# Edge preparation inside the kv table's steps, zeros of the dense matrix on GpSimd's queue, four banks in the node stage

## The diff under test

Weights and x are loaded before the edges. One edge group is prepared after each of the table's steps 0 to 6, the cell numbers after step 7, and two quads are matched and summed in each of the steps 9 to 48; the steps are unrolled on TensorE, VectorE and SyncE. To make room, x's transposes and the q, k, v products have one bank each where they had two. All 91 blocks of zeros are written by GpSimd's queue from the moment the weights are there, 14 KB per row from a zeroed row buffer, where ScalarE's transfers wrote pieces of 2 KB; VectorE waits for them before attention. `a_tab` is laid out so that a block's row is 14 KB in one piece, for the convolutions' loads as well. Scatters begin at batch 2. In the node stage, tiles go to four banks and VectorE's loop over pairs is unrolled.

```diff
-ZG = 5
-ZB = 2
-SB = 18
+QSTEP = 9
+SB = 2
...
-    a_blocks = a_tab.rearrange("(b n p f) a -> b p n (f a)", b=NBLK, n=KB, p=P)
+    a_flat = a_tab.rearrange("(b p f) a -> b p (f a)", b=NBLK, p=P)
+    a_chunks = a_tab.rearrange("(c p n f) a -> c p n (f a)", c=NCH, p=P, n=NT)
...
-        def key_quads(g):
-            step = -(-QUADS // (EG - 1))
-            return (min(QUADS, step * (g - 1)), min(QUADS, step * g))
+        def key_quads(n):
+            q = 2 * (n - QSTEP)
+            return (q, q + 1) if 0 <= q < QUADS else ()
...
+                for o_, i_ in wloads:
+                    sp.dma_start(o_, i_).then_inc(weights_in, 16)
+                sp.dma_start(xr[:, 0:NF, :], x[0:NF * P, :].rearrange("(i p) f -> p i f", p=P)).then_inc(x_in, 16)
+                sp.dma_start(xr[0:NR, NF, :], x[NF * P:N, :]).then_inc(x_in, 16)
                 for o_, i_ in loads:
                     sp.dma_start(o_, i_).then_inc(edges_in, 16)
...
-            steps_by_pairs(sp, 0, NT, save)
+            for n in range(NT):
+                save(n, n // 2, n % 2, n < 2)
+                if 1 <= n <= EG:
+                    save_edges(n - 1)
...
-                sp.dma_start(abuf[B % NBUF][:, :, 0:dcols(c)],
-                             a_blocks[c * (NT // KB) + b % (NT // KB), :, :, 0:dcols(c)]).then_inc(a_in[B % NBUF], 16)
+                n0 = b % (NT // KB) * KB
+                sp.dma_start(abuf[B % NBUF], a_chunks[c, :, n0:n0 + KB, :]).then_inc(a_in[B % NBUF], 16)
...
+            pool.wait_ge(zero_set, 1)
+            pool.wait_ge(weights_in, 16 * len(wloads))
+            for b in range(NBLK):
+                G.dma_start(a_flat[b, :, :], hd[:, 0:KB * 512]).then_inc(a_zeroed, 16)
             pool.wait_ge(tabs_complete, 1)
...
-                if par == 1:
-                    act.dma_start(a_blocks[ZG * EG + i, :, :, :], zeros).then_inc(a_zeroed, 16)
+                if 1 <= n <= EG:
+                    edge_columns(n - 1)
...
+            def table(n, par):
+                qs = key_quads(n)
+                if n + 2 < NT:
+                    turn(n + 2, par)
+                if key_quads(n - 1):
+                    sum_keys(key_quads(n - 1)[1])
+                if qs:
+                    turn_keys(qs[0])
+                if n + 1 < NT:
+                    project(n + 1, 1 - par)
+                if qs:
+                    sum_keys(qs[0])
+                    turn_keys(qs[1])
                 relate(n, par)
-            steps_by_pairs(pe, 0, NT - 3, table)
...
+                if 1 <= n <= EG:
+                    turn_edges(n - 1)
+            for n in range(NT):
+                table(n, n % 2)
...
-                if n >= 2:
-                    pe.wait_ge(y_sum, 8 * (n // 2 - 1) + 6 + n % 2 + 1)
-                M.matmul(bank[4 + n % 2][:, :], acc[:, n * P:(n + 1) * P], wa[:, :, :].rearrange("p t f -> p (t f)"),
+                if n >= 4:
+                    pe.wait_ge(y_sum, 8 * (n // 2 - 2) + 6 + n % 2 + 1)
+                M.matmul(bank[4 + n % 4][:, :], acc[:, n * P:(n + 1) * P], wa[:, :, :].rearrange("p t f -> p (t f)"),
...
+            def table(n, par):
+                qs = key_quads(n)
+                if n + 2 < NT:
+                    mask_x(n + 2, par)
+                if qs:
+                    match_keys(qs[0])
+                    if qs[0]:
+                        add_totals(qs[0] - 1)
+                    match_keys(qs[1])
+                    add_totals(qs[0])
+                copy_tab(n, n // 2, par)
+                if n < EG:
+                    edge_group(n)
+                if n == EG:
+                    cells()
...
             dve.wait_ge(tabs_complete, 1)
+            dve.wait_ge(a_zeroed, 16 * NBLK)
             V.memset(exw[:, :, :], 0.0).then_inc(exw_zero, 1)
...
-            with dve.Fori(0, NT // 2) as i:
+            for i in range(NT // 2):
                 y_rows(i, (0, 1))
             y_rows(NT // 2, (0,))
```

More of the change, by code:

```diff
@@ L96, in groups_before @@
     def groups_before(d):
-        return max(0, min(GQ, (d - LEAD) // PACE + 1)) if d >= LEAD else 0
+        return max(0, min(GQ, int((d - LEAD) / PACE) + 1)) if d >= LEAD else 0
     kv_tab = nc.dram_tensor("kv_tab", (N * R, 2 * D), F32, kind="Internal").ap()
@@ L170, in gnn @@
         bst = nodes[:, NT * (H + 1):NT * (H + 1) + NT * 6].rearrange("p (n s) -> p n s", s=6)
-        zero = nodes[:, 0:512]
         cell = sb("cell", [P, T1], I32)
         tot = sb("tot", [P, T1])
-        low9 = sb("low9", [P, 1], I32)
+        low = sb("low", [P, 2], I32)
         shf = sb("shf", [P, NT])
@@ L226, in gnn @@
             sem(n) for n in ("key_ready", "key_turned", "eq_ready", "tot_done", "base_turned", "tot_ready", "cell_ready"))
+        tot_added = sem("tot_added")
         zero_set, a_zeroed, cells_saved = (sem(n) for n in ("zero_set", "a_zeroed", "cells_saved"))
@@ L321, in gnn @@
         QUADS = T1 // GRP
-        def key_quads(g):
-            step = -(-QUADS // (EG - 1))
-            return (min(QUADS, step * (g - 1)), min(QUADS, step * g))
+        def key_quads(n):
+            q = 2 * (n - QSTEP)
+            return (q, q + 1) if 0 <= q < QUADS else ()
+        assert QUADS % 2 == 0 and EG + 2 <= QSTEP and QSTEP + QUADS // 2 <= NT
         block = ctx.enter_context(nc.Block())
@@ L339, in _, with save_edges @@
             with nc.allow_non_contiguous_dma(reason="short columns"):
+                for o_, i_ in wloads:
+                    sp.dma_start(o_, i_).then_inc(weights_in, 16)
+                sp.dma_start(xr[:, 0:NF, :], x[0:NF * P, :].rearrange("(i p) f -> p i f", p=P)).then_inc(x_in, 16)
+                sp.dma_start(xr[0:NR, NF, :], x[NF * P:N, :]).then_inc(x_in, 16)
                 for o_, i_ in loads:
                     sp.dma_start(o_, i_).then_inc(edges_in, 16)
[L342 to L348, removed]
+            def save_edges(g):
                 n = min(P, ET - g * P)
@@ L453, in _ @@
                             pattern=[[1, H], [0, DH]], channel_multiplier=-1).then_inc(consts_ready, 1)
-            G.iota(low9[:], [[0, 1]], base=511, channel_multiplier=0).then_inc(consts_ready, 1)
+            link.inc(G.iota(low[:, 0:1], [[0, 1]], base=511, channel_multiplier=0))
+            G.iota(low[:, 1:2], [[0, 1]], base=127, channel_multiplier=0).then_inc(consts_ready, 1)
             link.link(G.affine_select(out=tsel[:, :], in_=tsel[:, :], compare_op=ALU.is_ge, fill=0.0, base=0,
@@ L513, in _, with edge_columns @@
             al = Links(act, act_link)
[L514 to L522, removed]
+            def edge_columns(g):
                 n = min(P, ET - g * P)
@@ L525, in _ @@
                 S.activation(earr[:, :, g * P:g * P + n],
-                             bank[g % 2][:, :].rearrange("p (k t) -> p k t", k=4)[:, :, 0:n], ACT.Copy)\
+                             bank[7][:, :].rearrange("p (k t) -> p k t", k=4)[:, :, 0:n], ACT.Copy)\
                  .then_inc(edge_cols, 1)
@@ L535, in copy_xT @@
                     act.wait_ge(qkv_done, n - 1)
-                S.activation(xT[:, par, :, :], bank[par][:, :].rearrange("p (t f) -> p t f", t=T), ACT.Copy)\
+                S.activation(xT[:, par, :, :], bank[0][:, :].rearrange("p (t f) -> p t f", t=T), ACT.Copy)\
                  .then_inc(xT_ready, 1)
@@ L543, in copy_qkv @@
                     act.wait_ge(q_saved[par], 16 * i)
-                S.activation(qkv[:, par, :, :], bank[2 + par][:, 0:3 * D].rearrange("p (k f) -> p k f", k=3), ACT.Copy)\
+                S.activation(qkv[:, par, :, :], bank[2][:, 0:3 * D].rearrange("p (k f) -> p k f", k=3), ACT.Copy)\
                  .then_inc(qkv_ready, 1)
@@ L553, in copy_tab @@
                  .then_inc(kv_copied, 1)
-            act.wait_ge(edge_cols, EG)
             copy_xT(0, 0)
@@ L617, in _ @@
             act.wait_ge(consts_ready, 7)
+            act.wait_ge(edge_cols, EG)
             act.wait_ge(exw_zero, 1)
@@ L622, in attend @@
                 al.at((TPB + NG) * (b - 1) + NG + 2)
-                first = ZG * EG + (NT - 3) // 2 + ZB * (b - 1)
-                zero_blocks(first, max(first, min(NBLK, first + ZB)))
                 if not (isinstance(b, int) and b == NB - 1):
@@ L704, in _, with turn_edges @@
             pe.wait_ge(consts_ready, 7)
+            def turn_edges(g):
+                n = min(P, ET - g * P)
+                pe.wait_ge(edge_rows, g + 1)
+                if g:
+                    pe.wait_ge(edge_cols, g)
+                if g * P < T1:
+                    M.transpose(bank[1][:, g * P:g * P + n], ro[0:n, g % 2, 3, 0:1].to_broadcast([n, P]), ident[0:n, 0:n])\
+                     .then_inc(base_turned, 1)
+                for k, a in enumerate((ro[0:n, g % 2, 0, :], ro[0:n, g % 2, 1, :], ef[0:n, g % 2, 3, :], ewi[0:n, g, :])):
+                    last = M.transpose(bank[7][:, k * P:k * P + n], a, ident[0:n, 0:n])
+                last.then_inc(edge_turned, 1)
             def turn_keys(q):
                 pe.wait_ge(key_ready, GRP * q // P + 1)
```

(140 more changed lines are left out.)

## The program it belongs to

```python
# attention layer (8 heads of 16): k, q, v by node type, kw and m by edge type
k, q, v = (typed_linear(x, W, ntype) for W in (Wk, Wq, Wv))
a   = (typed_rel(k[src], rel_att, etype) * q[dst]).sum(-1) * rel_pri.T[etype] / sqrt(16)
ex  = exp(a - segment_max(a, dst)[dst])
h   = segment_sum(typed_rel(v[src], rel_msg, etype) * ex / segment_sum(ex, dst)[dst], dst)
h   = typed_linear(h, Wa, ntype)                  # the node stage
x   = layernorm(x + layernorm(x + gate * h + (1 - gate) * x) * gamma + beta)
# three convolutions: edges (src, dst, ew) and a loop of weight 1 at each node
deg = segment_sum(ew, dst) + 1
for W, b, g, be in convs:
    h = batch_norm(segment_sum((h @ W)[src] * dinv[src] * ew * dinv[dst], dst) + b) * g + be   # relu after the first two
x   = layernorm(x + h)
```

## Where the time went without the edit

| what | value |
|---|---|
| time, median of 3 (range) | 5624.51 us (5620.31 to 5637.23) |
| profiled execution: its time, its span | 5629.28 us, 5627.5 us |
| busy in the span | PE 3858.2 us, POOL 2591.3, DVE 2362.1, ACT 899.4 |
| transfers over the span | 1032.91 MB, mean 184 GB/s |
| VectorE's first edge cast, its last quad match | 46.95 us, 287.47 us |
| SyncE issues the small weights, then x | 42.83 to 89.42 us, 89.42 to 106 us |
| VectorE masks the first x tile for the table | 311.73 us |
| table's steps by VectorE's first copy of a step | 323.33, 329.77, 336.36 us |
| scatters (L465) | 320, 314.7 us busy, 100.2 us idle between them |
| last batch's index copy; node stage's last bn_stats | 2603.60 us; 3113.04 us |
| convolutions, 3200 to 5600 us | PE busy 2124.47 us of 2400, granted clock 0.89 to 0.99 |

### Its profile

How to read it: one execution, slowest core, us unless ns; L and a number is a source line. 1 busy time by engine, 2 the same in 40 slices (tenths; PEclk the granted TensorE clock), 3 DMA queues, 4 the chain that set the end, 5 groups by cost and what they waited for, 6 DMA issues and landing times. The chain is left out here.

```text
span 5627.5 us, 60889 instructions
## 1 busy us (share of the span) xinstructions
PE 3858.2 (69%) x16302; PEld 2643.8 (47%) x16302; DVE 2362.1 (42%) x7679; ACT 899.4 (16%) x2048; POOL 2591.3 (46%) x2705
## 2 busy tenths in 40 slices
PE   4978555555555555554025599998799996999992
PEld 4966455554444444444022354554445544545551
DVE  1332255554444444444015455333454335453335
ACT  0012144433333333333000300000000000000001
POOL 0000234445454544445740166666366664666662
PEclk9999766666566656566556799999899997999996
DMA  9646566663333333333000488877688885888871
GB/s 321 238 176 258 209 224 207 206 207 107 91 96 94 93 97 91 96 91 94 1 1 0 143 276 268 280 267 249 195 281 272 267 279 172 276 271 274 272 264 38
DMA packets 642231, 1032.91 MB, mean 184 GB/s; under 512 B 77907, under 2 KB 269064, under 8 KB 642034
## 3 DMA queue, kind: packets, MB, share of 16 engines
q1 hardware_dynamic: 459714, 653.61, 35.0%
q0 software_dynamic: 99328, 210.05, 12.3%
q10 hardware_dynamic: 82992, 166.99, 8.2%
HBM read 801.72 MB, written 228.66 MB: 183 GB/s over the span
## 5 line engine op out<-in xcount | busy, mean ns | idle before, releaser
L506 POOL DMA_INDIRECT stage<-h_tab,earr x1536 | 1453.4, 946 | 1085.6 <-issue 430.0
L975 PE MATMUL bank<-arena,xr 128*128 128x512 f32 (+1 forms) x3822 | 1722.6, 595 | 36.5 <-issue 25.0
L483 POOL DMA_INDIRECT arena<-kv_tab,idxr x832 | 807.4, 970 | 1678.4 <-DVE arena L1226 780.5
L975 PEld LDWEIGHTS bank<-arena,xr 128*128 128x128 f32 x3822 | 704.2, 193 | 779.6 <-issue 769.5
L1459 DVE TENSOR_TENSOR sums<-sums,bank 128x128 f32 x1536 | 438.3, 285 | 973.0 <-remote 671.9
L830 PE MATMUL bank<-oh,stage 128*128 128x128 f32 x1664 | 357.4, 374 | 388.0 <-issue 322.8
L833 PE MATMUL bank<-oh,arena 128*128 128x128 f32 x1664 | 358.2, 347 | 355.9 <-issue 354.6
L1430 DVE TENSOR_SCALAR oh<-iota_j,earr 128x128 f32<-128x128 f32 x1536 | 558.6, 370 | 89.6 <-DVE sums L1450 27.8
L947 PEld LDWEIGHTS bank<-oh,stage 128*128 128x128 f32 x3072 | 412.5, 199 | 346.6 <-issue 324.5
L947 PE MATMUL bank<-oh,stage 128*128 128x128 f32 x3072 | 440.4, 287 | 142.3 <-issue 122.0
L833 PEld LDWEIGHTS bank<-oh,arena 128*128 128x128 f32 x1664 | 313.8, 258 | 403.4 <-issue 403.4
(11 more groups left out here) (206 smaller groups left out, 3259.1 us busy)
## 6 DMA issues: line engine op xcount, KB each, us to landing
arena<-a_tab SPq DMA_DIRECT2D x252, 1792.0 KB
a_tab<-nodes ACTq DMA_DIRECT2D x91, 1792.0 KB
arena<-q_tab SPq DMA_DIRECT2D x832, 64.0 KB
kv_tab<-stage SPq DMA_DIRECT2D x48, 768.0 KB, 7.2
arena<-a_tab SPq DMA_DIRECT2D x21, 1568.0 KB
arena<-rel_d SPq DMA_DIRECT2D x52, 512.0 KB
stage<-h_tab,earr POOLq DMA_INDIRECT x1536
arena<-kv_tab,idxr POOLq DMA_INDIRECT x832
```

Source lines behind the costliest of these rows:

```text
L483: G.indirect_dma_start(kv[:, par, t, :], None, kv_tab, bass.IndirectOffsetOnAxis(idxr[:, par, t:t + 1], 0))\
L506: G.indirect_dma_start(gring[:, (q % NG) * GRP + s, :], None, h_tab[l], bass.IndirectOffsetOnAxis(src_i[:, t:t + 1], 0)).then_inc(row_land ...
L975: mm = M.matmul(o_[:, 0:cw], xr[:, n, :], abuf[B % NBUF][:, n % KB, 0:cw], start=n == 0, stop=n == NT - 1)
```

## Timing with the edit

Run time went up by 2.7%.

The changed kernel takes 5778.54 us (median of 8 runs, 5777.08 to 5780.49) against 5627.82 us (8 runs, 5620.31 to 5637.23): a ratio of 1.0268, 95% interval 1.0256 to 1.0279. It is slower by 2.7%. The profiled execution took 5778.1 us, its span is 5776.3 us.

| stage | before | after | difference |
|---|---|---|---|
| preparation and table, up to attention's first index copy | 664.84 | 902.27 | +237.4 |
| attention, up to the node stage's first instruction on VectorE | 2287.2 | 2275.8 | -11.4 |
| node stage, up to its last bn_stats | 161.0 | 87.9 | -73.1 |
| the rest (end of the node stage, convolutions, output) | 2514.5 | 2510.3 | -4.2 |
| span | 5627.5 | 5776.3 | +148.8 |

The account below looks back on a forecast made before the run. The prediction took TensorE's work to bound table and convolutions, with transfers allowing attention no start much before 625 us. From 5624 it took 35 (table), 60 (node stage) and 5 (convolutions): 5524, say 5525 us, between 5465 and 5600.

Parts of the forecast that it names:

- The step that failed: Ahead of attention: 163 MB of zeros and some 48 MB of tables at 376 GB/s take 560 us from about 55 us.
- Edges at 100 us: Before the table's steps: the edges have landed behind weights and x after an estimated 100 us.
- The table's steps: Table ahead of attention: eight steps of 9 us with edge work and 40 of 10.6 us with two quads.
- the 625: Attention's start, forecast near 625 us against 664.8 us before; 40 us saved, of which 35 were counted.
- Attention: about nothing: Attention: sixteen more batches with scatters add 80 us, 64 fewer scatters in the tail take 83 us away.
- Node stage: 60 us: Node stage: four banks overlap VectorE's work and wait, about 3.5 us per pair for 5.95; 24 pairs save 60 us.
- Convolutions: 5 us: Convolutions: bound by TensorE; loads in longer pieces may give 5 us.
- The way to slower: Ahead of attention: zeros at only 252 GB/s, 211 MB until about 890 us, time near 5780 us; slower given 0.08.

## Review

### Why the prediction was wrong

The forecast was 5525 us; the change made the kernel 2.7% slower, 5778.5 against 5627.8 us. The cause: all the zeros (167 MB by the profile, where 163 were counted) were started at once, in pieces of 14 KB, on a queue that shares the 16 transfer engines with SyncE's loads and saves. The engines served the two queues in turn, so the zeros took 98% of the engines' time from 100 to 300 us, VectorE waited 334.9 us for the edges, and attention started at 902.3 us, 237.4 us later than before. With the zeros spread over the table and the first attention batches again, by ScalarE and in 2 KB pieces, and all else of the change kept but the scatters' start and the place where VectorE waits for the zeros, attention started at 546.2 us instead of 902.3, and the kernel took 0.968 of the time before.

- **The step that failed** is the sentence that the transfers allow a start of attention near 625 us: 163 MB of zeros and 48 MB of tables at 376 GB/s make 560 us, from about 55 us on. It treated the transfers as one pool that is full or not full. The pool was even faster than that (428 GB/s), and the zeros were through at about 440 us. What counted was whose pieces waited. With the zeros held back until x and the edges had landed, the engines moved 9861 pieces of zeros and 9858 of SyncE's in the same 320 us: one for one, 125.73 MB against 7.30 MB. A short row then waits for a long one each time, and the pair took 0.52 us (320 us x 16 / 9861). The Trainium skill says on its page "DMA: Bandwidth & Descriptors", section "Queues, rings and completion order", that a transfer engine goes round the queues it has work for and changes only after a packet of typically 9 to 17 descriptors (single copy orders). The trace agrees on the turns. On their length it does not here, if the profile's packets are the page's: they went one for one, and from 100 to 300 us they held no more than one row on either queue (12.7 KB each on average for the zeros' rows of 14 KB, 500 B for SyncE's rows of 512 B). With each transfer of zeros cut in two they still went one for one (531 and 530 in 15 us).
- **Edges at 100 us.** The estimate took 100 us until the edges had landed behind weights and x; they landed at 440 us, when the zeros had run out. Piece for piece, the 6413 pieces of SyncE's queue from 60 to 440 us would have taken some 200 us had they lain evenly on 16 engines (6413 / 16 x 0.5 us, an estimate); the rest fits loads that lie on few engines, as the 92 pieces beside 1340 of zeros from 275 to 315 us suggest, but that was not tested. Putting the loads ahead of the zeros did not help (ratio 1.0232), because the edge rows that go out in steps 1 to 7 then waited 70 to 79 us per group. Zeros in 2 KB rows, which went out as pieces of 4 KB, took the edge wait to 77.8 us and the ratio to 1.0020; starting the zeros after the edge rows' saves took the ratio to 0.9957, with steps of 17 to 18 us while the zeros lasted. Each cures a part; of the runs made, only the one with the zeros spread out, which changes their queue, piece and pace together, removed the whole delay ahead of attention.
- **The table's steps.** 9 us with edge work and 10.6 us with two quads were forecast; undisturbed they took 10.1 and 9.0 us. The mechanism was right. The forecast's 100 us and its steps add up to 596 us, its transfers to 615, and no term of it gives the 625. The gain was too small: with the zeros spread, attention starts 119 us ahead of the kernel before (546.2 against 664.8), where 40 us were expected, but with only 47 of the 91 blocks of zeros started by then.
- **Attention: about nothing.** Right: 2275.8 us against 2287.2 in the changed kernel. Early batches with scatters take 40.7 us where 42.1 was counted, and the scatters left for the tail are fewer.
- **Node stage: 60 us.** Right in mechanism: 73.1 us were gained with four banks, as a pair of tiles takes 2.45 us and not the 3.5 that was expected; VectorE no longer waits.
- **Convolutions: 5 us.** The rest of the kernel is 4.2 us shorter; that this comes from the loads in longer pieces was only argued.
- **The way to slower** that was named, zeros so slow that they last until about 890 us, gave 5780 us. That this is close to what was measured is luck: the zeros were fast, through at about 440 us, and everything beside them was slow.

Still open: how much GpSimd's queue, apart from piece size and pace, contributes; zeros in 14 KB pieces on ScalarE's queue, or paced on GpSimd's, were not tried. With the zeros in 4 KB pieces the edges landed at 147.6 us, where about 100 us were expected for 2 KB; how much of that is the larger piece and how much loads on few engines was not separated.

### What to carry to other kernels

When a background transfer is moved or made more efficient, ask which other queue's short pieces must pass beside it, and count those pieces, on the engine that carries most of them, times the time of the background's piece; a sum of bytes over bandwidth does not show this. A write that nothing waits for soon belongs in the gaps of the transfers, paced by the work beside it: here, started all at once in long pieces, it cost more than everything that the change had gained.

### What the runs showed that was not expected

- Transfers with 14 KB pieces ran at 428 GB/s, against at most 376 GB/s in the 50 us stretches of the kernel before, with 2 KB pieces and more small ones beside them; the faster stream was the worse neighbour.
- SyncE was held for 48 us in starting three loads and for 143 us in starting eight while its queue moved so little, so later starts, the table's saves among them, were late as well (376.8 us for the first).
- GpSimd, too, stopped starting transfers: after 128 half transfers of 14 KB pieces, for 233.9 us, and with 2 KB rows after each 17 transfers, for 79 to 98 us.
